# Recommender tower: padded coefficient and id rows asked for sooner, and the sums of nine small-table loads shared among three engines

**Trace summary.** One profiled execution on the slowest core, in us unless ns is written; L12 is line 12 of the kernel. 1 busy time (PEld: TensorE's weight loads), 2 busy tenths in 40 slices (PEclk: granted clock), 3 DMA queues, 4 the chain that ended last, 5 costly groups with the idle time before them and its releaser, 6 DMA issues.

```text
span 222.0 us, 3434 instructions
## 1 busy us (share of the span) xinstructions
PE 182.5 (82%) x1238; PEld 141.9 (64%) x1238; DVE 124.0 (56%) x203; ACT 96.9 (44%) x348; POOL 133.7 (60%) x144
## 2 busy tenths in 40 slices
PE   0826008999999997797988897997989999999993
PEld 0601005444435353597988797797887899999882
DVE  2352004568666698876598399479439507345215
ACT  2700015344457642864683773394542513314230
POOL 3777716777777777777727777777777775000000
PEclk9955555999999999999999999999999999999999
DMA  6469999995679251392196395152111111000000
GB/s 225 128 227 296 278 295 387 395 290 177 183 227 301 74 170 25 108 338 65 28 357 253 54 405 199 30 192 55 24 29 24 27 27 24 3 0 0 0 3 1
DMA packets 12254, 32.87 MB, mean 148 GB/s; under 512 B 3320, under 2 KB 4679, under 8 KB 11086
## 3 DMA queue, kind: packets, MB, share of 16 engines
q1 hardware_dynamic: 7886, 28.19, 37.4%
q0 software_dynamic: 4352, 4.47, 9.1%
HBM read 32.57 MB, written 0.08 MB: 147 GB/s over the span
## 4 chain that ended last, share of the span: by engine, by line
PE 63%; DVE 14%; DMA 13%; ACT 5%; issue 3%; SPq 1%; DVEq 0%; ACTq 0%
PE h_ps L1050 24%; DMA rows<-in_coef 8%; PE looked_ps L991 6%; PE h_ps L960 5%; DVE strip_sums L572 4%; DMA kept<-in_ids_T 4%; PE h_ps L1083 4%; PE zt_ps L971 3%; PE sel_ps L960 3%; PE a_ps L951 3%; PE zt_ps L1026 3%; PE h_ps L1187 3%; DVE z L638 2%; PE h_ps L951 2%; PE zt_ps L982 2%
## 5 line engine op out<-in xcount | busy, mean ns | idle before, releaser
L481 POOL DMA_INDIRECT rows<-in_tbl,ids_sb x136 | 132.9, 978 | 52.3 <-issue 40.3
L1050 PE MATMUL h_ps<-zt_hi,w_hi 128*128 128x256 f32 x168 | 47.4, 282 | 1.3 <-DVE zt_lo L646 1.3
L1050 PE MATMUL h_ps<-zt_hi,w_lo 128*128 128x256 f32 x168 | 46.8, 279 | 0.0
L1050 PE MATMUL h_ps<-zt_lo,w_hi 128*128 128x256 f32 x168 | 46.8, 279 | 0.0
L1050 PEld LDWEIGHTS h_ps<-zt_hi,w_hi 128*128 128x128 f32 x168 | 31.5, 188 | 2.7 <-issue 2.4
L1050 PEld LDWEIGHTS h_ps<-zt_lo,w_hi 128*128 128x128 f32 x168 | 31.5, 188 | 0.3
L1050 PEld LDWEIGHTS h_ps<-zt_hi,w_lo 128*128 128x128 f32 x168 | 31.5, 188 | 0.0
L601 DVE SCALAR_TENSOR_TENSOR kept<-low_spread,const_sb,h_ps 96x512 f32<-96x512 uint8 (+1 forms) x24 | 17.7, 742 | 12.0 <-PE h_ps L960 12.0
L834 ACT ACTIVATE piece<-piece 128x64 f32<-128x64 f32 x100 | 24.0, 246 | 0.0
L572 DVE TENSOR_REDUCE strip_sums<-piece 128x24 f32<-128x1536 f32 (+1 forms) x12 | 21.2, 1767 | 0.0
L790 ACT ACTIVATE onehot<-a_ps 128x512 fp32r<-128x512 f32 x24 | 14.3, 595 | 14.8 <-PE a_ps L951 14.2
(11 more groups left out here) (125 smaller groups left out, 316.4 us busy)
## 6 DMA issues: line engine op xcount, KB each, us to landing
piece<-in_small SPq DMA_DIRECT2D x9, 1024.0 KB, 14.9
piece<-in_stream SPq DMA_DIRECT2D x8, 800.0 KB, 5.7
piece<-in_stream SPq DMA_DIRECT2D x8, 768.0 KB, 5.1
rows<-in_tbl,ids_sb POOLq DMA_INDIRECT x136, 3.1
piece<-in_w SPq DMA_DIRECT2D x2, 768.0 KB, 13.2
low_spread<-low_dram SPq DMA_DIRECT2D x6, 192.0 KB, 18.2
low_spread<-low_dram SPq DMA_DIRECT2D x3, 256.0 KB, 23.5
piece<-in_w SPq DMA_DIRECT2D x1, 512.0 KB, 6.5
```

Of the source, the lines that this page charges most:

```text
L481: nc.gpsimd.indirect_dma_start(out=rows[:, slot, t, f * D:(f + 1) * D], out_offset=None, in_=tables[f], in_offset=bass.IndirectOffsetOnAxi ...
L1050: last = nc.tensor.matmul(out_ap, lhs[a][:, k, m * P:(m + 1) * P], rhs[b][:, k * NB:(k + 1) * NB], start=(k == 0 and (a, b) == terms[0]), ...
```

**Starting point.**

| what | value |
|---|---|
| three executions, median (lowest, highest) | 223.93 us (223.5, 224.69) |
| the profiled execution, its own time | 223.83 us |
| its span | 222.0 us |
| mean granted TensorE clock | 0.939 |
| busy: TensorE, VectorE, ScalarE, GpSimd | 182.5, 124.0, 96.9, 133.7 us |
| TensorE in the chain that ended last | 63% |
| load of piece 6: issued, landed | 25.3 us, 24.1 us later |
| first weight load of the layers: issued | 46.06 us |
| turns end, layers begin, about | 93 us |

**Computes.**

```python
e = jnp.stack([tbl_0[ids[:, 0]], ..., tbl_38[ids[:, 38]]], axis=1)   # 2048 x 39 x 64
s = jnp.sum(e, axis=-1)                                              # 2048 x 39
z = s[:, ROW] * s[:, COL]                                            # all pairs, 741
h = jnp.concatenate([z, dense_ctx], axis=1)                          # 757
h = jnp.maximum(h @ W_top1 + b_top1, 0.0)                            # 512
h = jnp.maximum(h @ W_top2 + b_top2, 0.0)                            # 256
y = h @ W_top3
```

**Change tried.** The second coefficient load moves ahead of the wait for `low_digits_made`; the coefficient rows are padded from 67 to 80 and the id rows from 29 to 32. Groups 1, 2, 5, 7 and 8 stay on TensorE; groups 3 and 6 go to VectorE in two halves each, group 4 to ScalarE, one row after another in turns 5 to 13.

```diff
+ON_TENSOR = (1, 2, 5, 7, 8)
+ON_VECTOR = (0, 3, 6)
+ON_SCALAR = (4,)
+HALF_TURNS = {6: (3, 0), 8: (3, 1), 17: (6, 0), 19: (6, 1)}
+ROWS_SUMMED = range(5, 14)
...
+KF_ROWS = 16 * -(-KF // 16)
+LOW_FIELDS = 32
...
-            return tensor_turn(q) + 2
+            return tensor_turn(q) + 2 if q in ON_TENSOR else AHEAD * q - 2
...
-            sp.dma_start(coef_raw[0:KF, 0:COEF_FIRST * P], coef[:, 0:COEF_FIRST * P]).then_inc(coef_in[0], 16)
+            sp.dma_start(coef_raw[0:KF_ROWS, 0:COEF_FIRST * P], coef[:, 0:COEF_FIRST * P]).then_inc(coef_in[0], 16)
             load_piece(0)
-            sp.dma_start(low_ids, ids_T[NG:NF, :].rearrange("f (c b) -> (f c) b", b=QB)).then_inc(
+            sp.dma_start(low_ids, ids_T[NG:NG + LOW_FIELDS, :].rearrange("f (c b) -> (f c) b", b=QB)).then_inc(
                 low_ids_in, 16)
...
+            sp.dma_start(coef_raw[0:KF_ROWS, COEF_FIRST * P:], coef[:, COEF_FIRST * P:]).then_inc(coef_in[1], 16)
 
             sp.wait_ge(low_digits_made, 1)
...
-                if q == 1:
-                    sp.dma_start(coef_raw[0:KF, COEF_FIRST * P:], coef[:, COEF_FIRST * P:]).then_inc(
-                        coef_in[1], 16)
...
             for n in range(len(turns)):
-                for of in ON_TENSOR:
+                for of in range(1, NQ):
                     if n == split_turn(of):
                         split_sums(of)
                         place(of)
+                if n in HALF_TURNS:
+                    sum_half(*HALF_TURNS[n])
...
+            def sum_rows(q, rows_):
+                n = piece_of(q)
+                act.wait_ge(piece_in[n % PIECE_SLOTS], 16 * (n // PIECE_SLOTS + 1))
+                for row in rows_:
+                    there = piece[:, n % PIECE_SLOTS, row * D:(row + 1) * D]
+                    nc.scalar.activation(there, there, ACT.Copy,
+                                         accum_out=sums[:, sums_slot(q), row:row + 1]).then_inc(row_summed, 1)
...
                 one_hot(n, a_banks[n % A_RING])
                 if n == 2:
                     coefs(COEF_FIRST, NU)
+                if n in ROWS_SUMMED:
+                    turn, count = n - ROWS_SUMMED[0], len(ROWS_SUMMED)
+                    sum_rows(ON_SCALAR[0], range(SMALL_LOW * turn // count, SMALL_LOW * (turn + 1) // count))
```

More of the change, by code:

```diff
@@ L61 @@
 PIECE_SLOTS = 6
-ON_TENSOR = tuple(range(1, 9))
+ON_TENSOR = (1, 2, 5, 7, 8)
[3 more added lines that the diff above has]
+ROWS_SUMMED = range(5, 14)
 STREAM = tuple(range(9))
@@ L165, in sem @@
             return ctx.enter_context(nc.semaphore(name))
-        low_dram = nc.dram_tensor("low_dram", [F, T * P], u8, kind="Internal").ap()
+        low_dram = nc.dram_tensor("low_dram", [LOW_FIELDS, T * P], u8, kind="Internal").ap()
         high_dram = nc.dram_tensor("high_dram", [X, T * P], u8, kind="Internal").ap()
@@ L195, in build @@
         piece = sb("piece", [P, PIECE_SLOTS, ROWS_PER_PIECE * D])
-        sums = sb("sums", [P, 1, SMALL_LOW])
+        sums = sb("sums", [P, len(ON_VECTOR + ON_SCALAR), SMALL_LOW])
         sum_parts = sb("sum_parts", [P, 2, 2, SMALL_LOW], f32r)
@@ L208, in build @@
         digits = early[:, DIGITS:LOW_IDS].bitcast(i32).rearrange("p (t k) -> p t k", k=NL)
-        low_ids = early[0:QUADS * F, LOW_IDS:LOW_DIGITS].bitcast(i32)
-        low_digits = early[0:QUADS * F, LOW_DIGITS:LOW_DIGITS + QB // 4].bitcast(u8)
+        low_ids = early[0:QUADS * LOW_FIELDS, LOW_IDS:LOW_DIGITS].bitcast(i32)
+        low_digits = early[0:QUADS * LOW_FIELDS, LOW_DIGITS:LOW_DIGITS + QB // 4].bitcast(u8)
         high_ids = looked_T[0:QUADS * X, :].bitcast(i32)
@@ L289, in build @@
         piece_summed, tensor_summed = sem("piece_summed"), sem("tensor_summed")
+        row_summed = sem("row_summed")
         sums_copied, sums_turned = sem("sums_copied"), sem("sums_turned")
@@ L313, in piece_of, with sums_slot @@
             return STREAM.index(q)
+        def sums_slot(q):
+            return (ON_VECTOR + ON_SCALAR).index(q)
         def sums_of(q):
@@ L318, in sums_of @@
                 return zt_ps[1][:, :].rearrange("p (b g r) -> p b g r", b=QT, g=QT)[:, :, :, 0:2]
-            return sums[:, q, :].rearrange("p (b g r) -> p b g r", b=QT, g=QT)
+            return sums[:, sums_slot(q), :].rearrange("p (b g r) -> p b g r", b=QT, g=QT)
         def split_of(q, part):
@@ L394, in wait_summed @@
                     sp.wait_ge(tensor_summed, ON_TENSOR.index(STREAM[n]) + 1)
+                elif STREAM[n] in ON_SCALAR:
+                    sp.wait_ge(row_summed, SMALL_LOW)
                 else:
-                    sp.wait_ge(piece_summed, 2)
+                    sp.wait_ge(piece_summed, 2 * (ON_VECTOR.index(STREAM[n]) + 1))
             def wait_strip(strip):
@@ L539, in sum_half @@
                 nc.vector.tensor_reduce(
-                    sums[:, q, now],
+                    sums[:, sums_slot(q), now],
                     piece[:, n % PIECE_SLOTS, :].rearrange("p (r d) -> p r d", d=D)[:, now, :],
@@ L547, in split_sums @@
                     dve.wait_ge(sums_turned, ON_TENSOR.index(q) + 1)
+                elif q in ON_SCALAR:
+                    dve.wait_ge(row_summed, SMALL_LOW)
                 else:
-                    dve.wait_ge(piece_summed, 2)
+                    dve.wait_ge(piece_summed, 2 * (ON_VECTOR.index(q) + 1))
                 if q > 1:
@@ L1271, in coefficients @@
 def coefficients():
-    c = np.zeros((KF, NU, P), np.int16)
+    c = np.zeros((KF_ROWS, NU, P), np.int16)
     def put(u, at, feature, v):
@@ L1288, in coefficients @@
             put(NQ + i, p, streamed_column(i) - LOOK, p - STREAM_LOW // 2)
-    return c.reshape(KF, -1)
+    return c.reshape(KF_ROWS, -1)
 def constants():
@@ L1341 @@
     ids = np.asarray(inputs["ids"])[:, ORDER]
-    args = [put("ids", ids), put("ids_T", ids.reshape(P, T, NF).transpose(2, 1, 0).reshape(NF, T * P)), put("dense_ctx", inputs["dense_ctx"]),
+    ids_T = np.zeros((NG + LOW_FIELDS, T * P), ids.dtype)
+    ids_T[:NF] = ids.reshape(P, T, NF).transpose(2, 1, 0).reshape(NF, T * P)
+    args = [put("ids", ids), put("ids_T", ids_T), put("dense_ctx", inputs["dense_ctx"]),
             [put(f"tbl_{f}", inputs[f"tbl_{f}"]) for f in GATHERED],
```

**Estimate beforehand.** One load, the second coefficient rows, was taken to bound the kernel where the change acts. At most 19 us of gain, less 7.5 us for waits, ScalarE's rows and later loads, left 11.5 us: 212.5 us, range 206.5 to 218.

**Outcome.** New time over old: 0.9589, so faster.

| | before, in the same comparison | after |
|---|---|---|
| median (lowest, highest) | 223.73 us (223.5, 224.69) | 215.49 us (212.37, 219.46) |
| ratio after / before | | 0.9589, 95% interval 0.9515 to 0.9664 |
| the profiled execution, its own time | 223.83 us | 215.3 us |
| its span | 222.0 us | 213.5 us |
| mean granted TensorE clock | 0.939 | 0.968 |

The medians are of all four executions of each kernel; the ratio is formed from the fast ones alone, which leaves out 219.46 and 215.67 us of the new kernel, so that it gives a gain of 9.2 us where the medians give 8.2 us. The change is faster by some 4%.

The account below looks back on a forecast made before the run.

Parts of the forecast that it names:

- The coefficient stall: Before group 1's sums, ScalarE's conversion waits for the second coefficient rows; asked for early, some 13.5 us come off the chain.
- The id rows: The id rows' load, 9.44 us on its way before, may land about 1 us sooner.
- TensorE's saved sums: On TensorE three groups no longer need their sums, 3 x (0.99 + 0.55) = 4.6 us saved.
- VectorE's halves: VectorE's four half-group sums of 1.2 us each mostly fit its idle time.
- ScalarE's wait for piece 4: In turn 5, before the next one-hot, ScalarE waits for piece 4, due near 30 us; 4 to 5 us lost.
- ScalarE's pace: Summing 32 rows, 7.6 us over nine turns, makes ScalarE the slower engine there, taking back some 2 us.
- The rest: What is left of the gain, 11.5 us, should reach the end, with GpSimd's second gather about 5 us sooner.
- later pieces and the first weights: Loads after piece 4 and the first weights may cost 1 us more.
- The strongest way to no gain: Full queue holds turns to the old landings, ScalarE's rows on top: about 226 us; chance of slower 0.03.

**Why the prediction was right, and where it was not.**

The forecast was 212.5 us with 206.5 to 218, and 215.49 us was measured, against 223.73 us before. The direction, the range and the place of the gain were right; one term of the sum, ScalarE's wait, was about half as long as measured and left out the half clock behind it, and the cause that matters most, the number of rows in the coefficient load, was not named.

**The main cause.** The kernel became faster because the second coefficient load no longer lands late, and it is the number of its rows that does most of this. With the loads changed alone, and all sums of groups 1 to 8 on TensorE as before, the kernel took 210.47 us against 222.88 us. With the sums shared out and 80 rows at the old place it took 216.05 us, nearly as the full change; with 67 rows at the new place 221.61 us, and with 67 rows at the old place 225.37 us. The 67 rows took 16.95 us to land from the old place and about 17.6 us from the new one, the 80 rows 7.2 and 7.9 us. From 17.0 to 20.7 us the early 67 rows and two transfers behind them were outstanding, and the packets of SyncE's loads kept the 16 DMA engines busy for only 6.0% of the time, about as much as one engine can.

**The coefficient stall.** Forecast: some 13.5 us off the chain, as ScalarE's first copy of sums moves from 33.48 us to about 20 us. It moved to 19.15 us, 14.3 us. Right in size. But the forecast gave the early place as the reason and took it that rows asked for at 3 us are there before turn 2. Without the padding that step is false: asked for at 3.15 us, the 67 rows landed at 20.7 us, and held up what was queued behind them.

**The id rows.** Forecast: about 1 us. The low digits were ready for writing 0.8 us sooner than before.

**TensorE's saved sums.** Forecast: 4.6 us for three groups, so 3.1 us for two. With only groups 3 and 6 taken from TensorE the layers began 3.3 us sooner than with all eight groups left on it (72.06 against 75.32 us), and the kernel took 206.47 us against 210.47 us. VectorE's halves, forecast to fit its idle time, did.

**ScalarE's wait for piece 4.** Forecast: 4 to 5 us, the piece due near 30 us and turn 5 near 26 us. It was 8.6 us: the piece was there at 31.4 us, and turn 5's one-hot was done at 22.8 us, since the turns in front of it went faster than assumed. This is the term that was mis-sized. Its cost was larger still: from turn 5 to turn 8 the new kernel took 15.75 us, where the same kernel with group 4 back on TensorE took 5.03 us. The sum left out that TensorE stands idle as long and comes back at half clock, granted at 0.50 from 30 to 40 us: eight matmuls that took 1.06 us at 42 us took 1.94 us at 35 us.

**ScalarE's pace.** Forecast: some 2 us, from rows of 0.24 us each, 7.6 us in all. The rows took that, and the pace was right in size: from turn 8 to turn 16 the new kernel took 10.14 us, against 9.87 us with group 4 on TensorE, whose sums are some 1.5 us of that; this makes about 1.8 us. Crowded into fewer turns the same rows cost more. With the 32 rows moved to turns 9 to 13 the wait shrank to 1.3 us, yet turn 16 came only 3.5 us sooner than in the new kernel and 6.0 us later than with group 4 on TensorE: TensorE waited for the one-hots behind the rows, and its granted clock was 0.61 from 34 to 42 us, where it was 1.00 with the loads changed alone. That kernel took 212.98 us, which the intervals don't tell apart from the new kernel's time.

Together: putting group 4 on ScalarE cost 8 to 9 us (215.49 against 206.47 us; 0.9589 against 0.9216 of the time before), where the forecast's own terms make some 5 us (the wait and the pace, less one group's saved sums). That is more than the 4 to 5 us that groups 3 and 6 on VectorE brought. The sharing out as a whole cost 4 to 5 us with the new loads, and was 1.1% slower on top of the old ones.

**The rest.** Forecast: what is left of the lead reaches the end. It did: the layers' first matmul came 8.6 us sooner, and the span was 8.5 us shorter. GpSimd's wait of 4.7 us for the conversion was gone. The 1 us set aside for later pieces and the first weights shows nowhere between turn 16 and the layers, which lay 31.7 us apart and 33.7 us before. A larger lead would not have reached the end whole: with group 4 on TensorE the layers began 18.1 us sooner than before, and the span was 15.2 us shorter.

**The strongest way to no gain**, a full DMA queue that fixes every turn to the landings of before, did not happen. With the loads changed alone the queue was just as full (a DMA share of 1.02), and TensorE worked without a gap from 22 to 48 us. The queue held up the turns only where ScalarE asked for piece 4 seven turns before TensorE would have.

**What to carry to other kernels.**

When a small load takes far longer than larger ones beside it, look at the shape of it before its place: here, with the sums shared out, 80 rows in place of 67 brought 6 to 9 us at either place in the queue and the early place 1 to 4 us, and a badly shaped load moved to the front delays what it overtook. An engine with idle time isn't free for work that stands between two steps of the critical chain, above all when its data may not be there yet: ScalarE was busy for 44% of the span before, and 7.7 us of row sums on it cost 8 to 9 us, chiefly by a wait of 8.6 us for a load and the half clock behind it. The same kind of work on VectorE, whose pieces had landed when it came to them, cost nothing that could be seen. A change that moves the turns forward moves them towards loads that don't come sooner, so look up when each load lands against the new times and not the old ones. When several changes come together, time them apart: here one of three parts was a loss, larger than what another brought.

**What the runs showed of the hardware.**

- The same coefficient rows took 16.95 and 17.6 us to land as 67 rows (184.2 KB), and 7.2 and 7.9 us as 80 rows (220.0 KB). A write of 58 KB queued behind the 67 rows took 9.49 us; in the kernel before, ahead of them, it took 1.97 us. While the 67 rows, this write and a load of 1 MB were outstanding, from 17.0 to 20.7 us, the packets of their queue took 6.0% of the time of the 16 DMA engines.
- TensorE's granted clock was 0.50 from 15 to 22 us with the loads changed alone, where TensorE was busy for 4.01 of 7 us, 0.98 from 22 to 34 us, where it was busy all the time, and 0.61 in the stretch in which ScalarE's row sums, moved to turns 9 to 13, left it 5.65 of 8 us. In the full change TensorE stood idle for 8.99 us until 34.22 us, its granted clock was 0.50 from 30 to 40 us, and eight matmuls took 1.94 us at 35.27 us and 1.06 us at 42.04 us. A gap on TensorE so costs more than its length.
- A row sum of 128 x 64 on ScalarE is two entries in the trace, of 246 ns and 192 ns, which overlap: rows follow each other at 0.24 us.
